# A graph network on one core: pairs of destination rows from a table of next rows, and the resident x loaded in steps

## The chip, the cores and the metric

The kernel runs on one core of a Trainium2 chip. The metric is the device time of one execution in microseconds, as the median of the runs shown. In the core five engines have queues of their own: TensorE (PE), VectorE (DVE), ScalarE (ACT), GpSimd (POOL) and SyncE (SP). SP and ACT issue plain DMAs; the gathers, whose rows are named by an index, are issued by POOL. All DMAs share 16 DMA engines.

## The reference

There are 50,000 nodes with 64 features and 50,000 edges, sorted by destination. Three layers of an edge convolution follow one another; each yields one row per node, the mean over the node's edges.

```python
def _edge_conv(x, src, dst, w1, bb1, w2, bb2):
    xi = x[dst]
    xj = x[src]
    m = jnp.concatenate([xi, xj - xi], axis=-1)
    h = jax.nn.relu(m @ w1 + bb1) @ w2 + bb2
    agg = jax.ops.segment_sum(h, dst, num_segments=N)
    cnt = jax.ops.segment_sum(jnp.ones((dst.shape[0],), h.dtype), dst, num_segments=N)
    return agg / jnp.maximum(cnt, 1.0)[:, None]
for l in range(L):
    x = _edge_conv(x, src, dst, W1[l], b1[l], W2[l], b2[l])
    if l < L - 1:
        x = jax.nn.relu(x)
x = _layernorm(x0 + x, axis=-1)      # x0: the input x
```

## The kernel before

**Tiling.** The edges are padded to 98 groups (`NG`) of 512 (`G` = 128 partitions x `T` = 4). Four slots (`SLOTS`) of row buffers `rows`, index buffers `idx` and result buffers `made` are used in turn. One gather (`indirect_dma_start`, L434) fetches one row for each of the 128 partitions, so a group takes four.

**Before the layers.** POOL gathers the rows x[dst] of all 98 groups, and SP stores them in order of edges in `xi_rows` (its step `first`: wait for the group's gathers, load a later group's indices, store the rows). Meanwhile the edges of each node are counted: in 49 rounds VectorE and ACT (`signs`) make one-hot rows that TensorE multiplies (`onehot`, L501, L504). From the counts VectorE works out `facts`: where each node's run of edges starts and ends, and the scales. Then ACT's `table` builds `node_table` in 14 rounds of 7 groups: it loads x in tiles `xt`, adds two words with the node's places, and stores 132 KB a group. It also loads in steps `same_run`, the mask of the edges that continue the run before them, which layers 1 and 2 use. The scales are turned by TensorE into `feat_ps` and copied by VectorE. A long VectorE copy widens `pick` to `pick_pair`.

**The layers.** In layer 0 a group takes its far half from `node_table` by four gathers of x[src] and its near half from `xi_rows` by a plain load of SP. TensorE turns the group (L537, semaphore `turned`), ACT copies it, TensorE makes the first product (L595), ACT applies relu, TensorE makes the second product (L563), VectorE sums over runs by a scan, TensorE turns the sums back (L576), VectorE scales them into `made`, and ACT issues the store to `edge_rows`. In layer 0 VectorE also keeps the places that came with the rows (`end_of`, `start_of`, L851, L852; semaphore `places_kept`). SP's step `load` waits for `turned` of the group four earlier and then loads indices and near half of its group. Layers 1 and 2 gather from the result of the layer before, and each layer starts once the one before is stored. The last stage (`norm`) fetches two rows of `edge_rows[2]` with one pair gather (L451) and normalizes.

**Order.** Each engine works its instructions in order and waits on semaphores. Every gather of the program stands in POOL's one queue.

Of the kernel before, what the change touches and what calls it, by code (L numbers as in the profile page):

```python
# [44 lines left out]
P = 128  # L45
N = 50000
E = 50000
D = 64
# [14 lines left out]
XT_SLOTS = 7  # L63
XT_ROUNDS = NG // XT_SLOTS
CHUNK = R // XT_ROUNDS
# [3 lines left out]
OH_ROUNDS = NG * T // OH  # L69


def uses(k):

    return -(-(NG - k) // SLOTS)

# [6 lines left out]
def program(nc, x, src, dst, dst_next, dst_prev, dst_line, dst_line_back, w1, b1, w2, b2, out):  # L82
    ctx = ExitStack()
    with ctx:
# [18 lines left out]

        def by_group(table):
            return table[0:R, :].rearrange("(g p t) d -> g p (t d)", p=P, t=T)

# [19 lines left out]
        same_run = sb("same_run", [P, R], U8)  # L126
# [5 lines left out]
        pick_pair = sb("pick_pair", [NG, NG + 2, D], BF16)  # L132
        hi_i = sb("hi_i", [P, NG * T], I32)
        lo_i = sb("lo_i", [P, NG * T], I32)
        hi = sb("hi", [P, NG * T])
        lo = sb("lo", [P, NG * T])
        oh_hi = sb("oh_hi", [P, 2, OH // 2, NG], BF16)
# [16 lines left out]
        place_t = sb("place_t", [P, 2, NG, T])  # L154
# [3 lines left out]
        xt = [sb(f"xt{k}", [P, T, W]) for k in range(XT_SLOTS)]  # L158
        idx = [sb(f"idx{k}", [P, T], I32) for k in range(SLOTS)]
        rows = [sb(f"rows{k}", [P, T, PITCH]) for k in range(SLOTS)]  # L160
        flat = [r[:, :, :].rearrange("p t w -> p (t w)") for r in rows]
        feat = [sb(f"feat{k}", [P, G]) for k in range(2)]
        hidden = [sb(f"hidden{k}", [P, HH, G]) for k in range(2)]

        value = [sb(f"value{k}", [P, G]) for k in range(2)]
        sums = [sb(f"sums{k}", [P, G + 1]) for k in range(2)]
# [19 lines left out]
                    (mask_ps[0][:, :], mask_ps[1][:, :], feat_ps[0][:, :], feat_ps[1][:, :])]  # L186
# [22 lines left out]
        place_made = sem("place_made")  # L209
        facts_made = sem("facts_made")  # L210
        xt_loaded = sems("xt_loaded", XT_SLOTS)
        xt_filled = sem("xt_filled")
        xt_stored = sems("xt_stored", XT_SLOTS)
# [54 lines left out]
        def over_groups(eng, step, lag=0, first=1, size=SLOTS):  # L268


            for i in range(first):
                for k in range(size):
                    step(i, k)
            with eng.Fori(first, NG // size) as i:  # L274
                for k in range(size):
                    step(i, k)
            for n in range(NG // size * size, NG + lag):
                step(n // size, n % size)

# [37 lines left out]
        def _(sp):  # L317
# [7 lines left out]
            sp.wait_ge(edges_in, 48)  # L325

            def first(i, k):
                n = i * SLOTS + k
                if exists(n) and not (isinstance(i, int) and i == 0):
                    wait(sp, xi_stored[k], 16 * i)  # L330
                    sp.dma_start(idx[k][:, :], dst_row[:, cols(n)]).then_inc(idx_loaded[k], 16)
                if exists(n - 2):
                    s = slot_of(k, 2)
                    sp.wait_ge(gathered[s], 16 * T * (slot_uses(i, k, 2) + 1))
                    if isinstance(n, int) and n - 2 + SLOTS >= NG:

                        sp.dma_start(idx[s][:, :], src_i[:, cols(s)]).then_inc(idx_loaded[s], 16)
                    sp.dma_start(by_group(xi_rows)[bass.ds(n - 2, 1), :, :].rearrange("a p (t d) -> p (a t) d", t=T),  # L338
                                 rows[s][:, :, xi_part(0)]).then_inc(xi_stored[s], 16)

            over_groups(sp, first, lag=2)
            for l in range(L):
# [6 lines left out]
                def load_near(i, k):  # L349
                    sp.dma_start(rows[k][:, :, xi_part(l)],  # L350
# [4 lines left out]
                if l == 0:  # L355
                    for k in range(SLOTS):
                        sp.wait_ge(xi_stored[k], 16 * uses(k))
# [10 lines left out]
                def load(i, k):  # L368
# [7 lines left out]
                    load_near(i, k)  # L376

                over_groups(sp, load)
# [31 lines left out]
        def _(pool):  # L410
# [6 lines left out]
            pool.iota(iota_hi[:, :], [[1, NG]], base=0, channel_multiplier=0, allow_small_or_imprecise_dtypes=True)  # L417
            pool.drain().then_inc(constants, 1)
# [7 lines left out]
            def gather(table, turn, ready, places):  # L426


                def step(i, k):
                    if isinstance(i, int) and i == 0:  # L430
                        ready(k)
                    wait_alone(pool, idx_loaded[k], 16 * (turn * uses(k) + i + 1))
                    for t in range(T):
                        pool.indirect_dma_start(  # L434
                            out=places(k, t), out_offset=None, in_=table,
                            in_offset=bass.IndirectOffsetOnAxis(ap=idx[k][:, t:t + 1], axis=0)).then_inc(gathered[k], 16)
                over_groups(pool, step)

            def gather_pairs(table):

                def step(i, k):
                    n = i * 2 * SLOTS + k
                    s, at = k % SLOTS, k % 2 * 2
                    if isinstance(n, int) and n == 0:
                        edges_ready(L - 1)(0)
                    if k % 2 == 0:
                        wait_alone(pool, idx_loaded[k // 2], 16 * ((L + 1) * uses(k // 2) + i + 1))
# [8 lines left out]
            def nothing(k):  # L456
                pass

            def nodes_ready(k):
                if k == 0:  # L460
                    for j in range(XT_SLOTS):
                        pool.wait_ge(xt_stored[j], 16 * XT_ROUNDS)

            def edges_ready(l):

                def ready(k):
# [537 lines left out]
```

## Time and profile before

| | us |
|---|---|
| median of 3 runs | 2278.16 |
| the runs | 2276.99 to 2278.34 |
| the profiled execution's own time | 2277.2 |
| its span, first to last instruction | 2275.3 |
| busy: POOL / TensorE / ACT / VectorE | 1678.5 / 1384.9 / 1272.0 / 1220.6 |

Busy is the time in which an engine executes instructions other than waits, branches and DMA issues of SP and ACT. It is an average over stages: which engine sets the time of a stage has to be read from that stage. The number behind L is the line of the kernel before.

### The profile page before, as it was taken

To read this page: it belongs to the slowest core of one execution; us is meant where nothing else is said; L and a number is where in the kernel's file an instruction comes from. 1 tells how busy PE (TensorE), PEld (TensorE's weight loads), DVE (VectorE), ACT (ScalarE), POOL (GpSimd) and SP (SyncE) were. 2 spreads that over 40 slices of the span, in tenths; PEclk is the share of its full clock that TensorE was granted. 3 is DMA by queue.
4 is the path that set the end of the run, shared out by engine and by line. 5 is a ranking of instruction groups with operands and counts; after the bars stand their busy time and mean duration, and the time that the engine had idled before them with its cause. 6 is when DMAs were issued, how large, how long until landed. Compare 5 with 4: busy or idle time off the path is not lost.

```text
span 2275.3 us, 38392 instructions
## 1 busy us (share of the span) xinstructions
PE 1384.9 (61%) x6593; PEld 715.9 (31%) x6593; DVE 1220.6 (54%) x3085; ACT 1272.0 (56%) x2845; POOL 1678.5 (74%) x1778
## 2 busy tenths in 40 slices
PE   6840000008888888868888888868888888820000
PEld 2310000004444444434444444434444444410000
DVE  8970000004444444436666666656666666658877
ACT  7941100005655555545555555546666667668888
POOL 7777777777777777757777777757777777747776
PEclk9975555559999999989999999989999999965555
DMA  3269972233344334424444434435555555545555
GB/s 79 52 143 230 232 177 55 52 62 77 80 81 80 80 79 81 81 59 81 78 80 80 80 79 78 79 61 105 104 107 105 105 106 105 105 106 156 154 153 141
DMA packets 557275, 229.02 MB, mean 101 GB/s; under 512 B 463037, under 2 KB 527042, under 8 KB 557254
## 3 DMA queue, kind: packets, MB, share of 16 engines
q0 software_dynamic: 56448, 64.74, 18.4%
q1 hardware_dynamic: 298496, 78.63, 15.3%
q10 hardware_dynamic: 202310, 85.43, 14.2%
q14 instruction: 15, 0.12, 0.0%
q8 instruction: 6, 0.10, 0.0%
HBM read 137.27 MB, written 90.42 MB: 100 GB/s over the span
## 4 chain that ended last, share of the span: by engine, by line
POOL 50%; issue 30%; DMA 13%; DVE 3%; PE 2%; SPq 1%; POOLq 1%; DVEq 0%; ACT 0%; ACTq 0%
POOL rows L434 48%; DMA rows<-edge_rows,idx 8%; DMA idx<-start_of 2%; POOL rows L451 2%; DMA rows<-x_in,idx 1%; DMA idx<-dst_row 1%; DVE hidden L933 1%; PE feat_ps L537 1%; DVE hidden L953 1%; PE hidden_ps L595 1%; PE value_ps L563 1%; POOLq L274 0%; PE back_ps L576 0%; DVEq L933 0%; SPq L338 0%
## 5 line engine op out<-in xcount | busy, mean ns | idle before, releaser
L434 POOL DMA_INDIRECT rows<-edge_rows,idx x784 | 739.7, 944 | 267.5 <-issue 227.1
L595 PE MATMUL hidden_ps<-feat,w_sb 128*128 128x512 f32 x1176 | 587.9, 623 | 14.3 <-DVE feat L859 7.6
L537 PE MATMUL feat_ps<-ident,rows 128*128 128x128 f32 x1176 | 192.8, 287 | 554.7 <-DMA rows<-xi_rows 352.3
L434 POOL DMA_INDIRECT rows<-x_in,idx x392 | 375.5, 958 | 120.3 <-issue 115.2
L434 POOL DMA_INDIRECT rows<-node_table,idx x392 | 369.9, 944 | 119.5 <-issue 119.5
L685 ACT ACTIVATE value<-value_ps,b_sb 64x256 f32<-64x256 f32 x588 | 276.8, 471 | 297.9 <-PE value_ps L563 283.8
L701 ACT ACTIVATE hidden<-hidden_ps,b_sb 128x512 f32<-128x512 f32 x588 | 395.6, 687 | 58.5 <-PE hidden_ps L595 43.0
L677 ACT ACTIVATE feat<-feat_ps 64x512 f32<-64x512 f32 (+1 forms) x294 | 174.5, 594 | 420.9 <-PE feat_ps L537 392.6
L537 PEld LDWEIGHTS feat_ps<-ident,rows 128*128 128x128 f32 x1176 | 126.5, 142 | 790.1 <-issue 564.1
L859 DVE TENSOR_TENSOR_SCAN feat<-same_run,feat,feat_ps 64x512 f32<-64x512 f32 (+1 forms) x194 | 248.0, 1278 | 141.5 <-PE feat_ps L537 137.9
L563 PE MATMUL value_ps<-hidden,w_sb 128*64 128x256 f32 x2352 | 319.6, 392 | 0.4 <-ACT hidden L701 0.4
L887 DVE TENSOR_TENSOR_SCAN sums<-mask_ps,sums,value 65x512 f32<-65x512 f32 x194 | 248.0, 1278 | 106.9 <-ACT value L685 103.5
L595 PEld LDWEIGHTS hidden_ps<-feat,w_sb 128*128 128x128 f32 x1176 | 200.6, 190 | 276.2 <-issue 270.5
L451 POOL DMA_INDIRECT rows<-edge_rows,idx x196 | 190.7, 973 | 79.4 <-issue 62.9
L851 DVE COPY end_of<-rows 128x4 int32 (+1 forms) x98 | 17.4, 177 | 379.2 <-DMA rows<-node_table,idx 378.6
L903 DVE TENSOR_TENSOR_SCAN sums<-mask_ps,sums,value 128x512 f32<-128x512 f32 x98 | 125.9, 1284 | 131.9 <-ACT value L685 131.7
L576 PEld LDWEIGHTS back_ps<-ident,sums 65*128 65x128 f32 (+1 forms) x1180 | 178.0, 207 | 22.0 <-issue 13.3
L576 PE MATMUL back_ps<-ident,sums 65*128 65x65 f32 (+1 forms) x1180 | 179.4, 274 | 8.6 <-DVE sums L887 4.4
L563 PEld LDWEIGHTS value_ps<-hidden,w_sb 128*64 128x64 f32 x2352 | 142.6, 136 | 71.9 <-issue 3.7
L730 ACT ACTIVATE sq<-hidden,neg_mean 128x64 f32<-128x64 f32 x392 | 136.3, 348 | 14.5
L933 DVE SCALAR_TENSOR_TENSOR hidden<-rows,own_scale 128x64 f32<-128x64 f32 x392 | 95.0, 282 | 62.3 <-DMA rows<-edge_rows,idx 62.0
L627 ACT ACTIVATE made_all<-iota_lo,lo_offset 128x512 bf16<-128x512 int16 x196 | 122.3, 711 | 1.1 <-PE hidden_ps L504 1.0
(92 smaller groups left out, 1109.5 us busy)
## 6 DMA issues: line engine op xcount, KB each, us to landing
edge_rows<-made_all ACTq DMA_DIRECT2D x392, 128.0 KB
rows<-edge_rows SPq DMA_DIRECT2D x196, 128.0 KB, 2.8
rows<-edge_rows,idx POOLq DMA_INDIRECT x980
node_table<-xt ACTq DMA_DIRECT2D x98, 132.0 KB
xi_rows<-rows SPq DMA_DIRECT2D x98, 128.0 KB, 2.4
xt<-x_in ACTq DMA_DIRECT2D x98, 128.0 KB, 2.9
rows<-xi_rows SPq DMA_DIRECT2D x98, 128.0 KB, 2.5
rows<-x_in SPq DMA_DIRECT2D x98, 128.0 KB, 2.1
```

Source lines behind the costliest of these rows:

```text
L434: pool.indirect_dma_start(out=places(k, t), out_offset=None, in_=table, in_offset=bass.IndirectOffsetOnAxis(ap=idx[k][:, t:t + 1], axis=0) ...
L451: pool.indirect_dma_start(out=flat[s][:, a * 2 * D:(a + 1) * 2 * D], out_offset=None, in_=table, in_offset=bass.IndirectOffsetOnAxis(ap=id ...
L537: last = pe.transpose(feat_ps[k % 2][:, t:G:T], rows[k][:, t, 0:2 * D], ident[:, :])
L563: last = pe.matmul(value_ps[e * D:(e + 1) * D, :], w2_sb[:, l, h, :], hidden[b][:, h, e * G // 2:(e + 1) * G // 2], start=(h == 0), stop=( ...
L576: last = pe.transpose(back_ps[:, t, 0:wide], sums[k % 2][0:wide, 1 + t:G + 1:T], ident[0:wide, 0:wide])
L595: pe.matmul(hidden_ps[:, h, :], w1_sb[:, l, h * P:(h + 1) * P], feat[b][:, :], start=True, stop=True).then_inc(hidden_made, 1)
L677: act.activation(feat[k % 2][by_copy, :], feat_ps[k % 2][by_copy, :], ACT.Copy)\
L685: last = act.activation(value[b][0:D, e * G // 2:(e + 1) * G // 2], value_ps[e * D:(e + 1) * D, :], ACT.Identity, bias=b2_sb[e * D:(e + 1) ...
L701: act.activation(hidden[b][:, h, :], hidden_ps[:, h, :], ACT.Relu, bias=b1_sb[:, l * HH + h:l * HH + h + 1]).then_inc(hidden_kept, 1)
L730: act.activation(sq[:, :], res[k][:, t, :], ACT.Square, bias=neg_mean[:, t:t + 1], accum_out=var[k][:, 0, t:t + 1]).then_inc(squared, 1)
L859: dve.tensor_tensor_scan(along(l, feat[k % 2][xi_part(l), :]), same_run[xi_part(l), bass.ds(n * G, G)], along(l, feat_ps[k % 2][xi_part(l) ...
L887: dve.tensor_tensor_scan(along(l, sums[b][0:D + 1, 1:G + 1]), mask_ps[b][0:D + 1, :], along(l, value[b][0:D + 1, :]), carry, ALU.mult, ALU ...
```

## The change

- Only the destinations of groups 0 to 35 (`EARLY`) are gathered ahead and stored. These groups work in layer 0 as before.
- A table `next_rows` is made. Row r holds x[r'] with r' the next node behind r that has edges. It is made beside the first groups of layer 0 in 28 chunks: a chunk is two nodes of each of 7 segments of each partition's 392 nodes, taken from the end. SP loads the chunk of x and of the skip mask `skipped`, VectorE keeps the later row where the node has no edges (`make_ahead`, two instructions), SP stores it (`store_ahead`). The first chunk needs the row behind each segment: a chain of small VectorE and TensorE steps finds it, and 7 gathers fetch it.
- From group 36 on a group has no near load. Two pair gathers fetch for edge t the row of its destination and for edge t + 1 the row behind it in memory, as one run of 128 words; VectorE copies both to the near half and, where t + 1 has the destination of t, puts the row of t over it.
- x is loaded into one resident buffer `node_rows` in 7 pieces, issued by ACT between rounds of the counting. The places go through DRAM to reach its layout; ACT fills them in and stores the pieces as `node_table`. `xt` and ACT's loop `table` are gone. `feat`, `hidden`, `value`, `sums`, `same_run` and `pick_pair` share the resident buffer's memory, so `same_run` is loaded in four DMAs at group 35 of layer 0, and `pick_pair` is made at the start of layer 1.

The core of the diff:

```diff
+            def load_ahead(c, k):
+                at = bass.ds(SEG - (c + 1) * NEXT, NEXT)
+                sp.dma_start(ahead_skip[k][:, :, :], skipped...[:, :, at]).then_inc(ahead_skip_loaded[k], 16)
+                sp.dma_start(ahead[:, k, :, :, :], by_part(x)...[:, :, at, :]).then_inc(ahead_loaded[k], 16)
@@ SP, load(i, k, late)
                     load_index(i, k)
-                    load_near(i, k)
+                    if late:
+                        sp.dma_start(pair_idx[k][:, :], dst_word[:, cols(n)]).then_inc(pair_idx_loaded[k], 16)
+                        sp.dma_start(pair_same[k][:, :], same_prev[:, cols(n)]).then_inc(pair_same_loaded[k], 16)
+                    else:
+                        load_near(i, k)
+                    if l == 0 and late is False:
+                        c = n - SLOTS
+                            wait_alone(sp, ahead_made, c + 1)
+                            store_ahead(c, k)
+                        c, s, u = n - 1, slot_of(k, 1), slot_uses(i, k, 1)
+                                wait(sp, ahead_stored[s], 16 * u)
+                            load_ahead(c, s)
@@ POOL, gather_layer
+                    if late:
+                        wait_alone(pool, pair_idx_loaded[k], 16 * (i - early_uses() + 1))
+                        for a in range(T // 2):
+                            pool.indirect_dma_start(
+                                out=paired_rows[k][:, 2 * a:2 * a + 2, :]..., in_=row_and_next,
+                                in_offset=bass.IndirectOffsetOnAxis(ap=pair_idx[k][:, 2 * a:2 * a + 1], axis=0))
+                    gather(k, table, far_half(l, k))
+            over_groups(pool, gather_destinations, count=EARLY)
@@ ACT
+            for a in range(PIECES):
+                load_nodes(a)
+                with act.Fori(1 + a * SHARE, 1 + (a + 1) * SHARE) as i:
+                    signs(i)
+            act.dma_start(place_rows..., place_of_rows[:, :, :]).then_inc(place_stored, 16)
+            act.wait_ge(place_stored, 16)
+            act.dma_start(place_n[:, :, :], place_rows...).then_inc(place_in, 16)
+            for a in range(PIECES):
+                act.activation(node_rows[:, a * PIECE:(a + 1) * PIECE, D:W]..., place_n..., ACT.Copy)
+                act.dma_start(by_part(node_table)[:, a * PIECE:(a + 1) * PIECE, :], node_rows[...])
@@ VectorE
+                    if late and exists(n):
+                        dve.tensor_copy(near_half(0, k), paired_rows[k][:, :, :]).then_inc(copied, 1)
+                        dve.copy_predicated(near_half(0, k)[:, 1:T:2, :],
+                                            pair_same[k][:, 1:T:2].unsqueeze(2).broadcast_to([P, T // 2, D]),
+                                            paired_rows[k][:, 0:T:2, :]).then_inc(chosen, 1)
@@ TensorE, before the turning
-                        pe.wait_ge(near_loaded[k], 16 * (l * uses(k) + i + 1))
+                        if late:
+                            pe.wait_ge(chosen, n - EARLY + 1)
+                        else:
+                            pe.wait_ge(near_loaded[k], 16 * (nears_before(l, k) + i + 1))
```

## Rows read from the trace of the kernel before

**Rows 1.** The page's chain that ended last, shares of the span by engine.
```profile
POOL 50%; issue 30%; DMA 13%; DVE 3%; PE 2%; SPq 1%; POOLq 1%; DVEq 0%; ACT 0%; ACTq 0%
```

**Rows 2.** Line L434, its three uses: duration min/median/max ns, first and last start.
```profile
L434 POOL DMA_INDIRECT rows<-edge_rows,idx x784: 940/944/953, 1003.0 to 1994.9; - x196
L434 POOL DMA_INDIRECT rows<-x_in,idx x392: 940/944/4519, 4.6 to 498.3; - x196
L434 POOL DMA_INDIRECT rows<-node_table,idx x392: 940/944/961, 499.6 to 987.7; - x196
```

**Rows 3.** Busy us of each engine in four stretches, then granted clock, DMA share, GB/s.
```profile
20.00:100.00 80.00, 68.53 (x257) 26.25 (x256) 77.84 (x193) 79.68 (x129) 60.50 (x65) 1.00 0.26 53
...
200.00:300.00 100.00, 0.00 (x0) 0.00 (x0) 0.00 (x0) 11.45 (x54) 75.61 (x81) 0.50 0.94 230
...
400.00:480.00 80.00, 0.00 (x0) 0.00 (x0) 0.00 (x0) 0.00 (x0) 60.49 (x65) 0.50 0.28 53
...
600.00:700.00 100.00, 84.40 (x420) 45.58 (x420) 47.10 (x121) 58.40 (x101) 75.62 (x81) 1.00 0.40 80
```

**Rows 4.** Timeline at the counting's end: start us, us, engine, line, operation.
```profile
136.96 4.25 ACTq L638 DMA_DIRECT2D xt<-x_in  x6
...
138.87 0.69 DVE L785 COPY count<-hidden_ps 98x512 f32<-98x512 f32 x1 [1.59 <-PE hidden_ps L507]
...
141.23 0.55 DVE L794 TENSOR_SCALAR upto<-count,half_signs,upto 98x512 f32<-98x512 f32 x1
...
142.54 1.29 DVE L800 SCALAR_TENSOR_TENSOR facts<-upto,has 98x512 f32<-98x512 f32 x2
```

**Rows 5.** The page's DMA issues: count, KB each, us from issue to landing.
```profile
rows<-xi_rows SPq DMA_DIRECT2D x98, 128.0 KB, 2.5
```

**Rows 6.** DMA queues of POOL, SP, ACT from 600 to 700 us: share of 16 engines.
```profile
q0 software_dynamic: 2570, 2.71, 19.2%
q1 hardware_dynamic: 13440, 2.66, 13.1%
q10 hardware_dynamic: 2880, 2.62, 7.6%
```

**Rows 7.** DMA queue of ACT from 200 to 300 us: packets, MB, share.
```profile
q10 hardware_dynamic: 36344, 17.66, 66.1%
```

**Rows 8.** DMA queue of SP from 2100 to 2250 us: packets, MB, share.
```profile
q1 hardware_dynamic: 21044, 15.39, 34.0%
```

**Rows 9.** Timeline of one group of layer 0.
```profile
740.83 0.66 PE L537 MATMUL feat_ps<-ident,rows 128*128 128x128 f32 x4 [1.08 <-DMA rows<-node_table,idx]
...
741.05 0.40 DVE L852 COPY start_of<-rows 128x4 int32 x1
...
741.78 0.52 SPq L347 DMA_DIRECT2D idx<-src_i  x1
...
742.50 0.56 SPq L350 DMA_DIRECT2D rows<-xi_rows  x1
...
743.07 1.98 PE L595 MATMUL hidden_ps<-feat,w_sb 128*128 128x512 f32 x4
```

**Rows 10.** The page's group of the pair gathers: busy us, mean ns, idle before.
```profile
L451 POOL DMA_INDIRECT rows<-edge_rows,idx x196 | 190.7, 973 | 79.4 <-issue 62.9
```

**Rows 11.** Timeline of POOL and VectorE at 158 us.
```profile
157.73 4.52 POOL L434 DMA_INDIRECT rows<-x_in,idx  x1 [0.30 <-issue]
157.96 3.48 DVE L841 COPY pick_pair<-pick 98x6400 bf16<-98x6400 bf16 x1
```

**Rows 12.** Timeline, the first gather of layer 1.
```profile
1002.99 0.94 POOL L434 DMA_INDIRECT rows<-edge_rows,idx  x1 [14.37 <-DMA edge_rows<-made_all]
```

**Rows 13.** Timeline of TensorE in the first groups of layer 0.
```profile
506.52 1.08 PE L537 MATMUL feat_ps<-ident,rows 128*128 128x128 f32 x4 [352.34 <-DMA rows<-xi_rows]
508.29 3.78 PE L595 MATMUL hidden_ps<-feat,w_sb 128*128 128x512 f32 x4 [0.69 <-ACT feat L677]
...
514.08 1.98 PE L595 MATMUL hidden_ps<-feat,w_sb 128*128 128x512 f32 x4
```

More of the change, by code:

```diff
@@ L367, in _, with load @@
                     load_near(0, k)
-                def load(i, k):
+                def load(i, k, late):
                     if isinstance(i, int) and i == 0:
@@ L424, in _, with gather @@
                                base=-NG, pattern=[[1, NG + 2]], channel_multiplier=1).then_inc(constants, 1)
[L426 to L437, printed above, removed]
+            def gather(k, table, places):
+                for t in range(T):
+                    pool.indirect_dma_start(
+                        out=places[:, t, :], out_offset=None, in_=table,
+                        in_offset=bass.IndirectOffsetOnAxis(ap=idx[k][:, t:t + 1], axis=0)).then_inc(gathered[k], 16)
@@ L618, in _ @@
                     .then_inc(zero_row_in, 16)
+            act.wait_ge(line_compared, 2)
+            for a in range(2):
+                act.dma_start(goes_on[a, :].rearrange("(h c) -> h c", c=G), line_on[:, a, :]).then_inc(line_stored, 16)
             act.wait_ge(offset_made, 1)
@@ L664, in _ @@
-            table(0)
-            with act.Fori(1, XT_ROUNDS) as i:
-                table(i)
+            for a in range(PIECES):
+                load_nodes(a)
+                with act.Fori(1 + a * SHARE, 1 + (a + 1) * SHARE) as i:
+                    signs(i)
+            for i in range(1 + PIECES * SHARE, OH_ROUNDS):
+                signs(i)
+            act.wait_ge(place_made, 1)
+            act.dma_start(place_rows.rearrange("a (h c) -> h a c", c=G), place_of_rows[:, :, :]).then_inc(place_stored, 16)
@@ L668, in _, with stages @@
+            act.wait_ge(node_stored, 16 * PIECES)
             for l in range(L):
                 at = l * NG
-                def stages(i, k):
+                def stages(i, k, late):
                     n = i * SLOTS + k
+                    if l == 0 and isinstance(n, int) and n == EARLY - 1:
+                        act.wait_ge(line_stored, 32)
+                        for c in range(2):
+                            for a in range(2):
+                                act.dma_start(same_run[xi_part(a), c * R // 2:(c + 1) * R // 2],
+                                              goes_on[a:a + 1, c * R // 2:(c + 1) * R // 2].broadcast_to([D, R // 2]))\
+                                    .then_inc(runs_in, 16)
@@ L915, in stages @@
                                                      sums[b][0:D, 0:G], ALU.is_equal, ALU.mult).then_inc(behind_made, 1)
+                    if l == 0 and late is False and (not isinstance(n, int) or n < NEXT_CHUNKS):
+                        make_ahead(n, i, k)
                 if l == 1:
-                    dve.wait_ge(runs_in, 16 * 2 * XT_ROUNDS)
-                over_groups(dve, stages, lag=2, first=2 if l == 0 else 1)
+                    dve.wait_ge(runs_in, 16 * 4)
+                over_layer(dve, l, stages, lag=2, first=2 if l == 0 else 1)
             def norm(i, j):
@@ L925, in norm @@
                 if exists(n):
[L926 to L927 removed]
+                    dve.wait_ge(gathered[k], 16 * T * gathers_before(L, k) + 16 * (T // 2) * (turn + 1))
+                    dve.wait_ge(near_loaded[k], 16 * (nears_before(L, k) + turn + 1))
                     xs = [flat[k][:, (T + t) * D:(T + t + 1) * D] for t in range(T)]
                     own = [flat[k][:, (t // 2) * 2 * D:(t // 2) * 2 * D + D] for t in range(T)]
[L930 removed]
+                    prior = [flat[k][:, (t // 2) * 2 * D + D:(t // 2 + 1) * 2 * D] for t in range(T)]
                     def own_part(t):
```

368 lines of the change are left out of this document (256 added, 112 removed).

## The prediction

> **What bounds the kernel now.** I read the chain that ended last first: half of the span is POOL, nearly all in one line, and 30% is the time between its instructions [rows 1]. That line is the gather, and its three uses tile the span without a gap worth the name: the destination gathers run from 4.6 to 498.3 us, the node gathers from 499.6 to 987.7, then those of the later layers [rows 2]. A gather is 0.944 us with 0.30 behind it: (987.7 - 499.6) / 391 = 1.248 us each, whatever it fetches, so a group of four costs 4.99 us. The end is 1,764 gathers and pair gathers long (392 + 392 + 784 + 196), and whatever takes one off POOL's list takes about 1.25 us off the end, as long as nothing else becomes later than POOL.
>
> The stretches say how far the others are from that. During the counting ACT is busy 79.68 of 80 us and VectorE 77.84; in the first layer TensorE is at 84%, ACT at 58%, VectorE at 47%, the DMA engines at 0.40 [rows 3]. From 200 to 300 us, where the node table is built, the DMA engines are at 0.94, and POOL still does 75.61 us of work in 100, as anywhere: full DMA engines do not slow the gathers' issue.
>
> **What is removed.** Only 36 groups' destinations are gathered ahead: 392 - 144 = 248 gathers less. For groups 36 to 97 two pair gathers each stand in the first layer: 62 x 2 = 124. Seven gathers fetch the rows behind the segments. Net 248 - 124 - 7 = 117 gathers, 117 x 1.248 = 146 us, if POOL never waits. It will, at two places.
>
> **Wait 1: the node table.** POOL is through its 144 gathers at 4.6 + 144 x 1.248 = 184 us and the seven at 193. Before, the table was built by ACT in the shade of gathers up to 498 us, its price was nothing; that cover is gone. The counting's result is read at 138.87 us [rows 4]. ACT now issues seven loads of x amid its signs, and ACT is full. A DMA issue of ACT took 4.25 / 6 = 0.71 us, so +5.0; two small VectorE operations ahead of the one-hots add 0.8. Whether a load of 7,168 rows takes ACT longer to issue than one of 512 is not shown; the lower end is 0.71 each, the upper one, in proportion to the rows, 10 us each. Issues follow no such proportion: SP's index load of 128 rows took 0.52, its near load of 512 rows 0.56 [rows 9]; I take the lower. The facts that give the places are ready 143.8 - 138.9 = 5.0 us behind the count, the new place operation has 1,024 elements per row (512 took 0.55 [rows 4]): 1.1. Then two transfers in turn through DRAM, each an issue and about 2.5 us [rows 5]: 6. Places are back at 138.9 + 5.8 + 5.0 + 1.1 + 6 = 157 us.
>
> The stores are 50,176 rows of 264 bytes, 13.25 MB. ACT's queue moved 2.62 MB of about 1 KB pieces in 7.6 us of all 16 engines [rows 6], 345 GB/s, and 17.66 MB of smaller ones in 66.1 us [rows 7], 267 GB/s. So the stores are 38 to 50 us of full engines; I take 39, as the pieces are long. From 157 to 184 the destination gathers and their stores hold 0.28 of the engines [rows 3], which leaves 19; three first chunks of the next-row table are loaded in between, 2 us each: 13. The other 26 come after 184, nearly alone: 184 + 27 + 2 to land = 213 us. The ends are 208 and 230 (slower stores, later count). POOL waits 20 us here.
>
> **Wait 2: groups 0 to 31.** Beside them the whole next-row table is made: 28 chunks, each read (448 KB in 512-byte pieces), merged on VectorE, written back, with a skip mask of 896 pieces of 8 bytes. Of engine time: now 19.2 + 13.1 + 7.6 = 39.9 us in 20 groups, 2.0 us a group [rows 6]. SP's packets, mostly 256 bytes, took 13.1 x 16 / 13,440 = 15.6 ns; ACT's, mostly 1 KB, 7.6 x 16 / 2,880 = 42 ns; SP's 1 KB ones of the last stage average 34.0% of 150 us x 16 / 21,044 = 39 ns [rows 8]. Between these 512 bytes are 24 ns by length, 27 with the small packets in both averages allowed for: 1,792 x 27 / 16 = 3.0 us. The 8-byte pieces are under 15.6 ns: 0.3 to 0.9, I take 0.6. Together 2.0 + 3.6 = 5.6 us of engine time in a group of 4.99: the DMA engines are the bound, at about 5.7 a group. SP's queue is what passes this to POOL: behind its waits for a chunk merged and a chunk stored stand the index loads of the next groups. 28 x 0.7 = 20 us lost. The ends are 0 (24 ns, 0.3) and 28 x 2.6 = 73 us (42 ns for each 512-byte packet, 0.9).
>
> The Trainium skill (DMA: Bandwidth & Descriptors, the table of key figures) says a transfer below 512 bytes is under line rate because of a read-modify-write; the 8-byte masks are then dearer than their bytes. No row here prices them alone.
>
> **Hidden.** VectorE: two merges of 448 elements a group; `facts` took 0.65 for 512 [rows 4], so 1.2 us on top of 2.3 of 4.99. SP issues five DMAs a group, about 0.7 apart as in [rows 9], 3.5 of 5 us. The mask `same_run` (6.4 MB) now goes out at group 35 in four DMAs on ACT's queue; the store of group 33's rows queues behind some 30 to 40 us of it, VectorE may wait 10 us for that slot four groups later, and POOL, whose index loads hang on TensorE's `turned`, has 22.5 us less the 7 of a gather's landing and turning: no stall. If that cover fails, 10 us.
>
> **Groups 36 to 97** are six POOL operations: 62 x 6 x 1.248 = 464 us. A pair gather of 512 bytes a row took 0.973 in the last stage [rows 10], 0.03 more: +4. Each group adds a copy and a select to VectorE (some 0.3 + 0.2 us) ahead of the turning: latency, not throughput. They can touch POOL another way: at 157.73 a gather took 4.52 us in place of 0.94 while one VectorE copy of 3.48 us ran [rows 11]. The lower end of that for 62 copies of 256 elements is nothing (the first layer's copies of 0.18 us leave every gather at 940 to 961 ns [rows 2], and the copies themselves stretch to 0.40 [rows 9]), the upper one 62 x 0.3 = 19 us; I take nothing. The Trainium skill (SBUF — State Buffer, on the shared port pair) explains the row: an fp32 copy in the two-port mode and GpSimd lock each other out, whoever comes first keeps the pair for the whole instruction. By its "fully blocks" for each copy the sum would be up to 19 us later.
>
> **The long copy** of [rows 11] moves to the start of layer 1, where POOL waits 14.37 us for the last stores [rows 12]: it mostly fits in, +1.
>
> **Sum**, on the trace's clock: table 213, groups 0 to 35 180 + 20 = 413, groups 36 to 97 464 + 4 = 881, where before the last node gather ends at 988.7. That is 108 less, +1 for the copy: 107. The profiled execution took 2277.2 us (span 2275.3): 2170. The median lies 1 us above it: 2171.
>
> **Rivals.**
> - *The DMA engines have room* (25%). The 0.94 at which nothing suffered speaks for it, and the guessed packet price. Then groups 0 to 35 take 180, or the table is ready by 208: 2146 to 2158.
> - *A late table or longer late groups* (17%): loads that hold ACT, slower stores, a wait for chunks, VectorE copies that hold POOL. POOL's idle stretch ahead of its first node gather and the mean of its gathers tell which. Each is 10 to 30 us: 2190 to 2220.
> - *TensorE's clock* (5%). A late group has 4.2 us of TensorE in 7.5, far from the 84% at which the granted clock stays 1.00 [rows 3]; nothing here shows 56%. At the low level turning takes 1.08 in place of 0.66 and the first product 3.78 in place of 1.98 [rows 9, 13]; with the rest scaled alike 8.2 us a group, more than POOL's 7.5: at most 62 x 0.7 = 43 us, 2214. Against it: a full TensorE gets its clock back, as in the layer's first groups, where the product is back at 1.98 six microseconds later [rows 13], so it would only alternate. The Trainium skill (TensorE: Matmul & The Clock Gate, Part 1) says the low clock is the default and activity lifts it, which is the same direction.
> - *Slower than before* (4%): the pair gather is addressed in single words (`dst_word` is the row times 64). If POOL made more or shorter descriptors for that than for the pair gathers of [rows 10], each costs more; from 107 / 124 = 0.86 us more apiece the change loses. At 2 us more it would be 2171 + 248 = 2419. Only the row of 0.973 speaks against it, and its table is addressed by rows.
>
> The forecast as summed holds 49%, 2158 to 2190. The range leaves out the fastest corner and the last rival, and takes in the lower half of the late ones: 2142 to 2212. What this measurement tells from no change is about 0.2%, 4.6 us: only the last rival, and the worst ends together, come near it. Faster 0.95, same 0.01, slower 0.04.
>
> **What would show it.** The first node gather at about 213 us with some 20 us of POOL idle ahead of it, put down to stores of the table. From there to group 31 a DMA share above 0.9 and groups of 5.7 us, with POOL waiting for index loads of SP; if they are 4.99, the price of the packets was wrong. From group 36 on six POOL operations 1.25 us apart, a DMA share below 0.5, VectorE's copy ahead of TensorE. Layers 1 and 2 and the last stage as before, 107 us earlier. I am wrong if the first node gather is before 205 or after 230, if TensorE's clock falls in the late groups and their period with it, or if a pair gather is not near 0.97 us.

## The result, and the profile after

| | before | after |
|---|---|---|
| median of 4 runs, us | 2277.57 | 2214.43 |
| runs | 2276.66 to 2278.34 | 2213.35 to 2214.95 |
| ratio, 95% interval | | 0.9722, 0.9705 to 0.9739 |
| span of the profiled execution | 2275.3 | 2211.6 |

The change makes the kernel 63 us faster where 107 were forecast; the median lies 2 us above the range's end of 2212. The gathers by their lines, after (duration min/median/max ns, first and last start); they answer to [rows 2]:

```profile
L579 POOL DMA_INDIRECT rows<-edge_rows,idx x784: 940/944/1639, 940.5 to 1932.8; - x196
L579 POOL DMA_INDIRECT rows<-node_table,idx x392: 940/944/2394, 212.6 to 923.8; - x196
L579 POOL DMA_INDIRECT rows<-x_in,idx x144: 940/944/3078, 4.2 to 202.6; - x144
...
L602 POOL DMA_INDIRECT paired_rows<-next_rows,pair_idx x124: 940/944/1567, 415.4 to 918.1; - x124
```

The marks on the forecast's clock: first node gather 212.6 (forecast 213), first pair gather 415.4 (413), end of the last node gather 924.8 (881; before 988.6). Behind it all is as before to within about 1 us. So the sum holds up to group 35, and of the 44 us that are missing 41 lie in groups 36 to 97. The medians are 944 ns for each of these kinds, but the maxima are far above. POOL's groups (busy us, mean ns | idle before):

```profile
L579 POOL DMA_INDIRECT rows<-node_table,idx x392 | 415.5, 1060 | 119.5 <-issue 117.9 <-DMA idx<-src_i 1.2 <-DMA edge_rows<-made_all 0.3
L626 POOL DMA_INDIRECT rows<-edge_rows,idx x196 | 190.1, 970 | 78.5 <-issue 64.2 <-DVE arena L1169 14.0 <-DMA idx<-pair_row 0.3
L579 POOL DMA_INDIRECT rows<-x_in,idx x144 | 139.7, 970 | 60.0 <-issue 40.5 <-DMA xi_rows<-rows 17.9 <-DMA idx<-dst_row 1.2
L602 POOL DMA_INDIRECT paired_rows<-next_rows,pair_idx x124 | 122.7, 989 | 54.9 <-issue 54.6
```

The node gathers' mean rose from 944 to 1,060 ns: 45 us of POOL time in a column that looks like work. From 212.6 to 415.4 us alone (groups 0 to 35):

```profile
L579 POOL DMA_INDIRECT rows<-node_table,idx x144 | 158.9, 1103 | 43.9 <-issue 42.7 <-DMA idx<-src_i 1.2
```

POOL waits 1.2 us for SP's index loads in all; its groups are 5.63 us long because its gathers are 1.103. I had forecast the length and named the DMA engines as its cause. The extra time, looked at instruction by instruction, is always like this (timeline, us from the span's start, us):

```profile
666.16 0.94 POOL L579 DMA_INDIRECT rows<-node_table,idx  x1 [0.30 <-issue]
666.82 1.28 DVE L1100 TENSOR_TENSOR_SCAN arena<-mask_ps,arena 65x512 f32<-65x512 f32 x1 [1.73 <-ACT arena L852]
667.41 1.69 POOL L579 DMA_INDIRECT rows<-node_table,idx  x1 [0.30 <-issue]
...
668.02 0.27 DVE L1056 COPY rows<-paired_rows 128x256 f32<-128x256 f32 x1
668.44 0.31 DVE L1058 COPY_PREDICATED rows<-pair_same,paired_rows 128x128 f32<-128x128 int32 x1 [0.15 <-DVE rows L1056]
...
669.41 0.94 POOL L602 DMA_INDIRECT paired_rows<-next_rows,pair_idx  x1 [0.30 <-issue]
```

The gather that starts at 667.41, 0.59 behind the scan's start, ends at 669.10, 0.81 behind the copy's end. The copy itself is only 0.27 us long, and the gather had been running for 0.61 when it began. In groups 38 to 97, 46 gathers start 0.16 to 1.23 us behind a scan's start and are longer by 1.34 us less that distance, 1.18 down to 0.11; they all end 0.8 behind the copy. A gather that starts at most 0.14 behind the scan's start, or ahead of it, keeps 0.944. So do seven that start 0.20 to 0.46 behind it, all in groups whose number is a multiple of four, as in group 64:

```profile
658.38 1.28 DVE L1100 TENSOR_TENSOR_SCAN arena<-mask_ps,arena 65x512 f32<-65x512 f32 x1 [1.00 <-ACT arena L852]
658.68 0.94 POOL L579 DMA_INDIRECT rows<-node_table,idx  x1 [0.30 <-issue]
659.58 0.27 DVE L1056 COPY rows<-paired_rows 128x256 f32<-128x256 f32 x1
```

In these groups the program's loop turns between the scan and the copy. By the trace VectorE is through with the loop's register and branch instructions, and so comes to the copy, 0.67 us behind the scan's start; in the other groups it is through with the copy's waits 0.16 behind it. Where the loop turns, the next gathers start 0.90 behind the scan's start or later, and all eight are held. So the hold begins when VectorE's queue comes to the ready copy, while the scan still runs, and ends with the copy.

In groups 0 to 31 it is the same with the chunk's first select (`make_ahead`, L1045) behind the scan. Over 0.944 each, the 144 node gathers of groups 0 to 35 took 23 us more and the 372 late gathers and pair gathers 28 us more.

The other part is one stall. Timeline of POOL and VectorE behind group 35, where the run mask is loaded:

```profile
416.33 2.68 ACTq L837 DMA_DIRECT2D arena<-goes_on  x4
...
436.62 0.94 POOL L579 DMA_INDIRECT rows<-node_table,idx  x1 [0.31 <-issue]
441.37 0.17 DVE L1064 COPY end_of<-rows 128x4 int32 x1 [13.50 <-DMA rows<-node_table,idx]
...
454.94 0.94 POOL L602 DMA_INDIRECT paired_rows<-next_rows,pair_idx  x1 [17.38 <-issue]
```

The piece of the chain for it, with the time from issue to the turning, and ACT's and POOL's queues from 416 to 445 us (packets, MB, share of 16 engines):

```profile
429.12 25.09 DMA rows<-node_table,idx
```
```profile
q10 hardware_dynamic: 409, 5.58, 93.6%
q0 software_dynamic: 256, 0.40, 6.7%
```

A gather issued at 429.12 landed 25 us later. TensorE's turning waits for it, SP's index loads for that, POOL for them. Of ACT's 409 packets 217 are rows of the mask, 25,088 bytes each, and one of them lasts 1.96 us.

Before group 0 there is a wait too, but not the one I had forecast:

```profile
166.59 0.94 POOL L579 DMA_INDIRECT rows<-x_in,idx  x1 [0.30 <-issue]
183.00 0.94 POOL L579 DMA_INDIRECT rows<-x_in,idx  x1 [15.46 <-DMA xi_rows<-rows]
...
173.70 11.73 SPq L445 DMA_DIRECT2D idx<-dst_row  x1
...
187.75 1.02 DVE L1027 MEMSET arena<- 1x512 f32 x2 [28.87 <-DMA node_table<-arena]
```

The table was in DRAM at 187.7 us, before POOL needed it. POOL had lost its time earlier: its ahead gathers waited for SP's stores of destination rows, which stood behind the table's stores. That cost it 16 us.

### The profile page after: what moved, and what is told of

It reads as the page before. It is cut to its first block, busy times and chain, and to the rows that moved or that the text cites. A ratio compares the mean times of both kernels' runs of the same rounds, so it can differ in the third digit from the quotient of the medians.

```text
span 2211.6 us, 37494 instructions
## 1 busy us (share of the span) xinstructions
PE 1456.0 (66%) x6587; PEld 745.9 (34%) x6587; DVE 1283.6 (58%) x3277; ACT 1251.8 (57%) x2754; POOL 1618.1 (73%) x1662
## 3 DMA queue, kind: packets, MB, share of 16 engines
q1 hardware_dynamic: 318560, 88.40, 17.4%
## 4 chain that ended last, share of the span: by engine, by line
POOL 47%; issue 26%; DMA 19%; PE 3%; DVE 3%; SPq 1%; ACT 1%; POOLq 0%; DVEq 0%; ACTq 0%
POOL rows L579 40%; DMA rows<-edge_rows,idx 8%; POOL paired_rows L602 5%; DMA idx<-start_of 2%; DMA xi_rows<-rows 2%; POOL rows L626 2%; DMA rows<-node_table,idx 2%; DMA rows<-x_in,idx 2%; PE feat_ps L704 1%; DVE arena L1149 1%; DMA idx<-dst_row 1%; PE value_ps L730 1%; PE hidden_ps L762 1%; DVE arena L1169 1%; DMA idx<-src_i 1%
## 5 line engine op out<-in xcount | busy, mean ns | idle before, releaser
L762 PE MATMUL hidden_ps<-arena,w_sb 128*128 128x512 f32 x1176 | 609.8, 642 | 15.1 <-DVE arena L1072 4.5
L579 POOL DMA_INDIRECT rows<-node_table,idx x392 | 415.5, 1060 | 119.5 <-issue 117.9
L852 ACT ACTIVATE arena<-value_ps,b_sb 64x256 f32<-64x256 f32 x588 | 276.6, 470 | 336.1 <-PE value_ps L730 321.1
L868 ACT ACTIVATE arena<-hidden_ps,b_sb 128x512 f32<-128x512 f32 x588 | 394.9, 686 | 83.5 <-PE hidden_ps L762 68.8
L730 PE MATMUL value_ps<-arena,w_sb 128*64 128x256 f32 x2352 | 351.0, 423 | 0.4 <-ACT arena L868 0.4
L1072 DVE TENSOR_TENSOR_SCAN arena<-arena,feat_ps 64x512 f32<-64x512 f32 (+1 forms) x196 | 250.4, 1278 | 159.1 <-PE feat_ps L704 155.5
L1100 DVE TENSOR_TENSOR_SCAN arena<-mask_ps,arena 65x512 f32<-65x512 f32 x196 | 250.5, 1278 | 141.9 <-ACT arena L852 141.1
L762 PEld LDWEIGHTS hidden_ps<-arena,w_sb 128*128 128x128 f32 x1176 | 210.6, 200 | 300.4 <-issue 294.4
L743 PEld LDWEIGHTS back_ps<-ident,arena 65*128 65x128 f32 (+1 forms) x1180 | 179.9, 209 | 25.9 <-issue 13.9
L743 PE MATMUL back_ps<-ident,arena 65*128 65x65 f32 (+1 forms) x1180 | 181.1, 279 | 8.4 <-DVE arena L1100 4.4
L579 POOL DMA_INDIRECT rows<-x_in,idx x144 | 139.7, 970 | 60.0 <-issue 40.5
```

The source lines that it names most:

```text
L579: pool.indirect_dma_start(out=places[:, t, :], out_offset=None, in_=table, in_offset=bass.IndirectOffsetOnAxis(ap=idx[k][:, t:t + 1], axis ...
L730: last = pe.matmul(value_ps[e * D:(e + 1) * D, :], w2_sb[:, l, h, :], hidden[b][:, h, e * G // 2:(e + 1) * G // 2], start=(h == 0), stop=( ...
L743: last = pe.transpose(back_ps[:, t, 0:wide], sums[k % 2][0:wide, 1 + t:G + 1:T], ident[0:wide, 0:wide])
L762: pe.matmul(hidden_ps[:, h, :], w1_sb[:, l, h * P:(h + 1) * P], feat[b][:, :], start=True, stop=True).then_inc(hidden_made, 1)
L852: last = act.activation(value[b][0:D, e * G // 2:(e + 1) * G // 2], value_ps[e * D:(e + 1) * D, :], ACT.Identity, bias=b2_sb[e * D:(e + 1) ...
L868: act.activation(hidden[b][:, h, :], hidden_ps[:, h, :], ACT.Relu, bias=b1_sb[:, l * HH + h:l * HH + h + 1]).then_inc(hidden_kept, 1)
```

## The experiments

All stand beside runs of the kernel before on the same chip. "Gain" is against the changed kernel, by the ratios: (0.9722 - ratio) x 2277.6 us; the intervals leave it open by 5 to 7 us.

**One wait more ahead of the late copy.**

```diff
+                        dve.wait_ge(summed, at + n - 1)
                         dve.tensor_copy(near_half(0, k), paired_rows[k][:, :, :]).then_inc(copied, 1)
```

> The changed kernel with one wait more: in groups 36 to 97 VectorE's copy of the paired rows waits for the end of the scan that stands ahead of it in VectorE's queue. Theory A (a VectorE copy that is ready behind a running scan keeps POOL from starting a gather from the scan's start to 0.8 us behind the copy; that is the 28 us by which the gathers of groups 38 to 97 are longer than 0.944): the gathers of these groups fall from a mean of 1.02 to about 0.96 us, the time from 2214 to 2190, 2188 to 2196. Rival B (the copy holds POOL only while it runs itself, wherever it stands): the copy still runs for 0.27 us at much the same place, 2208 to 2215. Rival C (the longer gathers come from the wider, word-addressed pair gather or from full DMA engines): no change, 2214.

Measured: 2184.51 us, ratio 0.959 (0.9571 to 0.9608), gain 30. The pair gathers' mean is 946 ns, and over the 350 gathers and pair gathers from 455 us on 1.7 us are left of the extra time (28 before). An instruction that waits for the scan's end makes the kernel faster. The copy's own 0.27 us cost next to nothing. The time is 3 us below the range of theory A: in this trace groups 0 to 35 were shorter by 3 us too.

**The copy on ACT.**

```diff
-                        dve.tensor_copy(near_half(0, k), paired_rows[k][:, :, :]).then_inc(copied, 1)
@@ ACT, ahead of its other work of the group
+                    if late and exists(n):
+                        act.wait_ge(paired[k], 16 * (T // 2) * (i - early_uses() + 1))
+                        wait_alone(act, turned, n - SLOTS + 1)
+                        act.activation(near_half(0, k), paired_rows[k][:, :, :], ACT.Copy).then_inc(copied, 1)
```

> The changed kernel with the late groups' copy of the paired rows on ACT in place of VectorE; the select stays on VectorE behind it. Theory A and rival B both expect the gathers of groups 38 to 97 to be back at 0.944 to 0.96 us and the time at 2186 to 2196. Rival C (pair gather or DMA engines): the gathers stay at a mean of 1.02, 2214. If the select of 0.31 us is what holds POOL: half of the gain at most, 2200 to 2214.

Measured: 2185.54 us, ratio 0.9586 (0.957 to 0.9602), gain 31, pair gathers 944 ns. The pair gather has the price of any other; the select, which stays on VectorE but waits for the copy, holds next to nothing (four gathers, by at most 0.11 us).

**The suspected cost by itself, in the kernel before.** Four kernels add one VectorE instruction on spare buffers behind the sums' scan of each group of layer 0.

```diff
+                        if l == 0:
+                            dve.tensor_copy(spare[1][:, :], spare[0][:, :]).then_inc(spare_made, 1)        # probe_copy
+                            # probe_wait: dve.wait_ge(summed, at + m + 1) ahead of the same copy
+                            # probe_add: dve.tensor_tensor(spare[1][:, :], spare[0][:, :], spare[0][:, :], ALU.add)
+                            # probe_reduce: dve.tensor_reduce(spare[1][:, 0:1], spare[0][:, :], mybir.AxisListType.X, ALU.add)
```

> The kernel before with a VectorE copy of 128 x 256 fp32 between two spare buffers added right behind the sums' scan of each group of layer 0, with nothing to wait for; the output does not depend on it. Theory A: about 0.46 us a group as in the late groups of the changed kernel, 98 x 0.46 = +45 us, 2310 to 2335, the node gathers' mean from 0.944 to about 1.06. Rival B (only the copy's own 0.27 us counts): at most 98 x 0.1 = +10, 2278 to 2288. Rival C: no change, 2278.

> The same spare copy in the kernel before, but it first waits for the end of the scan ahead of it. Theory A: it takes what its own 0.27 us can, 0 to 10 us, 2278 to 2288. Rival B: the same as the spare copy without the wait, whatever that shows. Rival C: no change, 2278.

> The kernel before with the spare VectorE instruction behind each scan of layer 0 ready at once as in the spare copy (which made it 2.4% slower, 2335), but a sum of two SBUF operands (128 x 256 fp32) in place of a copy. If any VectorE instruction that is ready behind the scan holds POOL: 2325 to 2340. If it takes the copy's fast mode: 2278 to 2284. If two operands of SBUF hold it, but for a shorter time: between, 2290 to 2325.

> The kernel before with the spare VectorE instruction behind each scan of layer 0 ready at once, as in the spare copy (2.4% slower) and the spare sum of two operands (3.0% slower), but a sum over 256 elements of one SBUF operand, which has neither two SBUF operands nor the copy's fast mode. If any instruction that is ready behind the scan holds POOL: 2325 to 2345. If it takes an instruction that reads SBUF twice over: no change, 2273 to 2282.

| spare instruction | us | ratio, interval | node gathers, mean ns |
|---|---|---|---|
| copy, ready | 2334.94 | 1.0243, 1.0226 to 1.026 | 1,076 |
| copy, waits for the scan | 2280.08 | 0.9999, 0.9989 to 1.0009 | 949 |
| sum of two operands, ready | 2343.31 | 1.0298, 1.0281 to 1.0315 | 1,119 |
| sum over one operand, ready | 2276.36 | 0.9997, 0.9987 to 1.0007 | 944 |

The sum of two operands lies 3 us above the highest range that was given for it.

Timeline of the ready copy, and of the one that waits:

```profile
599.22 1.28 DVE L894 TENSOR_TENSOR_SCAN sums<-mask_ps,sums,value 65x512 f32<-65x512 f32 x1 [0.96 <-ACT value L688]
599.66 1.85 POOL L437 DMA_INDIRECT rows<-node_table,idx  x1 [0.30 <-issue]
600.42 0.26 DVE L897 COPY spare<-spare 128x256 f32<-128x256 f32 x1
```
```profile
601.12 1.28 DVE L894 TENSOR_TENSOR_SCAN sums<-mask_ps,sums,value 65x512 f32<-65x512 f32 x1 [1.00 <-ACT value L688]
601.48 0.94 POOL L437 DMA_INDIRECT rows<-node_table,idx  x1 [0.30 <-issue]
602.44 0.29 DVE L898 COPY spare<-spare 128x256 f32<-128x256 f32 x1
```

Both gathers start some 0.4 us behind the scan's start; only the first is held. The two sums take the same time, 0.39 us, so it is not the length that tells them apart. So the cost takes two things: an instruction of the right kind (a copy from SBUF to SBUF, a sum of two SBUF operands, by the traces of the change a select; not a sum over one operand), and that it has nothing to wait for while the scan runs. Then POOL is kept from a gather as soon as VectorE's queue has come to that instruction. In the kernel with the ready copy nothing stands between it and the scan, and it holds gathers from 0.09 us behind the scan's start, in every group alike. Whether anything but a scan ahead of the instruction does the same was not tested.

The Trainium skill (SBUF — State Buffer, Who interferes with whom) names the kinds: VectorE instructions in the two-port mode, and those with two SBUF inputs against a GpSimd instruction that reads SBUF. The copy, the sum of two operands and the sum over one agree with that. The same section reports a probe in which `tensor_tensor` did not stall a DMA of GpSimd; here the sum of two operands held the gathers, to a mean of 1,119 ns, and the measurement decides. The time of the hold differs too: the Trainium skill gives it as the instruction's own; here a copy of 0.27 us costs a gather up to 1.18.

**The same wait ahead of a chunk's first select.**

```diff
+                    wait_alone(dve, summed, n)
                     later = after_rows[:, :, :] if first else ahead[:, (k - 1) % SLOTS, :, 0, :]
```

> The changed kernel with one wait more: the first select of each chunk of the next-row table waits for the end of the scan ahead of it. In the profile of the changed kernel groups 0 to 31 took 5.6 us each with POOL never waiting; its gathers were 1.10 us long in place of 0.944. Theory A (the select, ready behind the running scan, keeps POOL from starting): the gathers of this stretch fall to about 0.97, the groups to about 5.1 us, the time from 2214 to 2195, 2190 to 2202. Rival D (the step of the prediction: the DMA engines, at a share of 0.95 there, are the bound): the gathers shorten, but POOL now waits for index loads and the groups stay at 5.5 to 5.7, 2210 to 2216.

Measured: 2196.10 us, ratio 0.9649 (0.9633 to 0.9665), gain 17. The first pair gather now starts at 397.9 us, 184.5 behind the first node gather: 5.12 us a group. POOL in two stretches of it and in groups 8 to 23 alone, with the DMA share in the column ahead of the GB/s:

```profile
212.00:300.00 88.00, 67.05 (x69) 0.90 0.97 227
300.00:400.00 100.00, 76.23 (x79) 0.98 0.82 196
...
254.50:337.20 82.70, 63.18 (x64) 0.96 1.07 256
```

The DMA engines are busier than before, at 0.97, and POOL works 76 us in 100. In groups 8 to 23 the times of the packets add up to 1.07 of what 16 engines have: 5.5 us a group, near the 5.6 of the forecast, in groups of 5.17 us. So the times of packets overlap, and their sum is not the least time that a group can take, which was the step of the prediction. In the trace groups 0 to 35 are 18 us shorter; the late gathers, which this edit does not touch, are held for 33 us in place of 28.

**The run mask in short pieces**, first spread over 14 x 4 groups (28 DMAs), then all at the old place (14 DMAs).

```diff
-                        for c in range(2):
+                        for c in range(7):                                  # runs_here; R // 2 becomes R // 7
                             for a in range(2):
                                 act.dma_start(same_run[xi_part(a), c * R // 7:(c + 1) * R // 7], goes_on[a:a + 1, ...]...
@@ runs_spread, in place of it
+                    if late == 2 and k == 0:                               # 2: groups EARLY to EARLY + 55
+                        for a in range(2):
+                            act.dma_start(same_run[xi_part(a), bass.ds((i - early_uses()) * RUN_CHUNK, RUN_CHUNK)], ...
```

> The changed kernel with the run mask loaded in 28 DMAs of 64 x 3,584 bytes, two at every fourth group from group 36 on, in place of four DMAs of 64 x 25,088 bytes at group 35. Theory E (the gathers, index loads and stores of other queues wait behind these long packets: the landing of group 36's gathers was 19.7 us late and POOL stood still for 17.4 us): the stall is gone, 2197, 2194 to 2200. Rival (the slots or the first pair gathers' own chain cause the stall): it stays, 2212 to 2216. If short pieces cost elsewhere what they save: 2205 to 2212, with POOL waiting in several places.

> The changed kernel with the run mask loaded at the same place, group 35, and the same bytes, but by 14 DMAs of 64 x 7,168 bytes in place of four of 64 x 25,088. Theory E (packets: other queues' DMAs wait one long packet for each of theirs; a gather issued at 429.1 us landed 25.1 us later): the landing is late by a third of that and POOL's stall of 17.4 us is gone or under 3 us, 2195 to 2201; ACT needs 8 us for the issues, which the slack of 15 us takes. Rival F (6.4 MB ahead, whatever the packets): the stall stays at 15 to 20, 2211 to 2218.

Measured: spread 2185.17 us, ratio 0.9621 (0.9596 to 0.9646), gain 23; here 2198.86 us, ratio 0.9647 (0.9628 to 0.9666), gain 17. With the same bytes at the same place, in pieces of 7 KB for 25 KB, the stall of 17.38 us is down to one of 2.68. Spread, there is none. The gain of 23 is more than the stall, and the time is below the forecast range of 2194 to 2200; in this trace the late gathers' extra time is 19 us in place of 28, as the scans fall elsewhere against the gathers. Why they do I did not try to settle.

**The node table in short pieces.**

```diff
-                act.dma_start(by_part(node_table)[:, a * PIECE:(a + 1) * PIECE, :], node_rows[:, a * PIECE:(a + 1) * PIECE, :])...
+                for b in range(PARTS):                                      # 4 parts
+                    at = slice(a * PIECE + b * PIECE // PARTS, a * PIECE + (b + 1) * PIECE // PARTS)
+                    act.dma_start(by_part(node_table)[:, at, :], node_rows[:, at, :]).then_inc(node_stored, 16)
```

> The changed kernel with each piece of the node table stored by four DMAs of 3,696 bytes a partition in place of one of 14,784; the same bytes at the same time. In the changed kernel POOL stood still for 15.5 us at 167 us, waiting for the store of destination rows in SP's queue, and the first node gather came right behind POOL's ahead gathers at 212.6. Theory E (queues take turns by packets, and SP's 256-byte packets wait behind 14.8 KB ones): the stall shrinks to under 5 us, the first node gather comes at 198 to 202, the time falls to 2200 to 2205. Rival F (the bytes ahead count, not their packets: the engines are full from 157 to 188 us): the stall stays, 2212 to 2216.

Measured: 2200.98 us, ratio 0.9684 (0.9668 to 0.9701), gain 9. POOL's wait for SP's stores fell from 17.9 to 5.4 us, and the first node gather starts at 198.7, 14 us earlier:

```profile
L580 POOL DMA_INDIRECT rows<-node_table,idx x392: 940/944/2131, 198.7 to 909.4; - x196
L580 POOL DMA_INDIRECT rows<-x_in,idx x144: 940/944/2478, 4.3 to 188.7; - x144
```

The bytes are the same, so it is the packets that SP's DMAs wait for, as with the mask. The short pieces have a price: the table is in DRAM at 193.6 us, 5.9 later than in long ones. The Trainium skill (DMA: Bandwidth & Descriptors, Queues, rings and completion order) says that each engine takes turns between its queues by whole packets, which agrees. The 9 us by the runs against 14 in the trace lie just within what the intervals leave open.

**All four**, and with 32 groups gathered ahead in place of 36.

> The changed kernel with the four edits together: the late copy waits for the scan, the chunk's first select waits for the scan, the run mask in 28 short DMAs over 14 x 4 groups, the node table's pieces in four stores each. One by one they gave 30, 18, 29 and 13 us against the 2214 of the changed kernel; the first and the third overlap by some 10. If the rest adds up: first node gather at 199, group 36 at 383, the first gather of layer 1 at 865, 2134, 2126 to 2146. If the DMA engines become the bound of groups 0 to 31 once POOL is no longer held and the table comes early: 2146 to 2165.

> The four edits together, and EARLY = 32 in place of 36: four groups less are gathered ahead (16 gathers) and have pair gathers (8) instead. POOL is through its ahead gathers at 173 and now waits for the node table, ready at 188 to 192; the next-row table has no groups to spare behind its last chunk, a wait of about 5 us. If POOL's list is what counts: 190 + 32 x 5.1 + 5 + 66 x 7.5 puts the first gather of layer 1 at 868 us, as with all four edits, 2130 to 2145. If the chunk's chain is late by more: 2145 to 2160.

Measured: all four 2136.13 us, ratio 0.9381 (0.9365 to 0.9396); with 32 groups 2139.31 us, ratio 0.9393 (0.9377 to 0.9409). The single gains are 30 + 17 + 23 + 9 = 79, together 78. That they agree so well is partly luck, as the traces show (us; extra time is a gather's time over 0.944):

| kernel | extra time, groups 0 to 35 | extra time, late groups | POOL's wait behind group 35 |
|---|---|---|---|
| changed | 23 | 28 | 17 |
| late copy waits | 20 | 2 | 16 |
| late copy on ACT | 22 | 0 | 17 |
| select waits | 5 | 33 | 16 |
| mask spread | 24 | 19 | 0 |
| mask here, short | 19 | 34 | 2 |
| table short | 18 | 34 | 16 |
| all four | 4 | 1 | 0 |

The waiting select and the short table each put 5 to 6 us more of late gathers under the copies, which lessens their single gains, and the spread mask took 9 us of them away; with all four edits none of that counts. POOL's groups with all four:

```profile
L585 POOL DMA_INDIRECT rows<-node_table,idx x392 | 374.1, 954 | 120.5 <-issue 116.4 <-DMA idx<-src_i 4.1
...
L585 POOL DMA_INDIRECT rows<-x_in,idx x144 | 139.2, 967 | 44.4 <-issue 40.8 <-DMA xi_rows<-rows 1.8 <-DMA idx<-dst_row 0.9
L608 POOL DMA_INDIRECT paired_rows<-next_rows,pair_idx x124 | 117.2, 945 | 37.8 <-issue 37.8
```

From 2277 the change gives 141 us once POOL is let work; 117 gathers less are 146. With 32 groups POOL waits 17.4 us for the node table, which its short pieces make later, and the wait eats what the shorter list gives; the two kernels do not differ beyond their intervals.

## Why the prediction was wrong

- **The bound was right**: POOL's list sets the end, a gather is 1.248 us, 117 less are worth 146 us. All four edits together reach 141.
- **Wait 1, right sum by luck, wrong cause.** The first node gather came at 212.6 for 213. But the table took 152 to 187.7 us, not to 213: its long pieces moved at 389 GB/s from 160 to 184 us beside the other queues, where I had 345 from 1 KB pieces with the engines to themselves. POOL lost 16 us elsewhere, because I weighed SP's stores by their bytes and share and not by the packets they queue behind. Of the counting's delay (5.8 forecast) 1.0 us was seen: the count is read at 139.90 for 138.87.
- **Wait 2, right sum by luck, wrong cause.** Groups 0 to 35 took 202.8 for 200 us. The packets were priced rightly (512 bytes took 28 to 29 ns, forecast 27), but the sum of their times was taken for time that POOL must wait, and they did not bind even at a share of 1.07. [rows 3] had said so: POOL lost nothing at 0.94. The loss was the held gathers, 23 us, for which the forecast, that counted the merges as VectorE time alone, had nothing.
- **The step that failed: "I take nothing" for VectorE's copies.** My ends were 0 and 19 us, with the copy's own length as the most it could hold. It cost 28 us, and the first selects of the chunks, for which I had no term at all, 23. [rows 11] had the facts: the gather ended 0.81 us behind the copy, was longer by 3.58 us than its 0.94, which is more than the copy's own 3.48, and had started 0.23 ahead of it. VectorE was then still at the operations on the weights that stand ahead of the copy:

```profile
156.71 1.32 DVE L836 TENSOR_TENSOR w_sb<-w_sb,w1b_over 64x256 f32<-64x256 f32 x3
```

Whether POOL was held first by the last of these or by the ready copy behind it, the rows do not say; but a copy that holds a gather which had started ahead of it does not fit what I took from the Trainium skill (SBUF — State Buffer, Who interferes with whom), that whoever comes first keeps the pair. I took the first layer's small copies as the nearest row, but those wait for a gather's landing: in 86 of 96 groups they start later than the scan's end. In the other ten they follow it at once and still hold nothing; the trace does not settle whether they were ready too late or are too small to count (4 elements a partition).
- **The second step: the run mask's cover.** I gave 15 us of slack and 10 us for its loss, by a store of `made` that VectorE would wait for. What came late was the gathers themselves: one landed 25 us behind its issue, and POOL stood still for 17.
- **Mis-sized, small.** The pair gather costs what any gather costs: +4 forecast, 0 measured (944 ns on ACT's variant). The long copy's move: +1 forecast, the gap before layer 1 grew from 14.4 to 15.7. Late groups: 464 + 17 + 28 = 509, measured 509.
- **The rivals.** Late groups longer by 10 to 30 us was the one that came, with 17%, by one of its mechanisms, the copies that hold POOL; the mask's stall came on top, and together they passed the 30. The rival with 25%, that the DMA engines have room, was right in its mechanism and wrong in its time, as the held gathers took its place. TensorE's clock did fall, to a mean granted clock of 0.84 from 455 us on, and as forecast it alternated without moving POOL: the first product takes 1.98 or 1.99 us in 39 of the 60 groups behind 455 us and 2.24 to 3.31 in the others, and POOL's waits for index loads in layer 0, but for the stall, are 1.2 us in all.
- **The signs.** None of the three that I had named for being wrong came: the first node gather was in time, the clock did not take POOL with it, a pair gather's mean was 0.989, near enough to 0.97. None of them looked at the mean of the late gathers.

## What to carry to other kernels

When descriptors come from POOL, an added VectorE instruction is priced by what stands ahead of it in VectorE's queue and not by its own length: let it wait for the end of that instruction, or give it to ACT. This is shown for copies, selects and sums of two SBUF operands behind a scan. Look at the mean of a gather beside its median; a held gather shows as work and never as a wait. A large DMA with long rows delays small DMAs of the other queues by its packets: cut it to rows of a few KB when something on the path is loaded beside it, and expect it to end somewhat later itself. Packet times that add up to more than a stage's length do not yet make the DMA engines its bound.

## What the runs showed of the hardware that I had not expected

- A ready VectorE copy of 0.27 us behind a scan of 1.28 us costs a gather up to 1.18 us, and 0.56 us a group over a whole layer (2334.9 against 2280.5 us, 98 groups); behind a wait for the scan the time does not change (2280.1).
- The hold begins when VectorE's queue comes to the copy: 0.09 us behind the scan's start with nothing between them, 0.16 with a wait that is already met, later than 0.46 where the loop turns.
- With the select waiting, the DMA share was 0.97 from 212 to 300 us and 1.07 in groups 8 to 23, and gathers were 1.28 and 1.29 us apart for 1.25.
- From 160 to 184 us the table's rows of 14.8 KB moved at 389 GB/s, all queues together at 409, and an index load of 2 KB kept SP's queue for 11.73 us in that stretch (0.51 elsewhere).
